# Edge-tile gathers into a ring, a joint output stage and moved zeroing in a four-layer graph network

### What does this kernel compute?

```python
# layer 1: two rounds of 8-head attention over the edges (src -> dst)
# layer 2: filtered convolution, 64 wide
h = (x @ W_node_to_message.T) @ W_lin1.T
C = 0.5 * (jnp.cos(edge_weight * (PI / 5.0)) + 1.0)
m = h[src] * ((edge_attr_12 @ W_radial_to_message.T) * C[:, None])
agg = segment_sum(m, dst)
x = layernorm(x + (agg @ W_lin2.T + b_lin2) @ W_message_to_node.T)
# layer 3: one table of 256-wide rows for each of 8 relations
hW = einsum('nd,rde->rne', x, weight)
m = segment_sum(hW[edge_type_8, src], dst)
x = layernorm(x + x @ sl_w.T + sl_b + m / max(deg, 1))
# layer 4: gated messages, scattered by src with indirect writes that add into tables in memory
```

### What was edited?

The pass over slots now gathers per edge tile: 98 groups of 8 tiles instead of 104 groups of 8 slots. Rows of tile t land in a ring of 80 places (10 groups), and TensorE reads the place that a register (`tring`) names; the convolution keeps 5 gather buffers and rings its messages, the relation pass rings the gathered rows. Source rows, relation rows and weights by edge tile are made in the index stage, stored and loaded back before the convolution. The filter inputs of a group now come in one DMA instead of 8. The two output stages are one, `phase_conv_rel`, in which the projection of the next chunk of 5 node tiles is interleaved with the relation products of the current one. The tables are zeroed from SyncE's queue during the relation pass.

```diff
@@ new constants @@
+RING = 10
+LAG = RING - NT // GROUP - 1
+NTG = TP // GROUP
@@ phase_index @@
-                for a in range(6):
-                    dve.wait_ge(moved, a + 1)
-                    nc.vector.tensor_copy(slot[:, a, :].rearrange("p (h s) -> p h s", h=2), psum[a % 2][:, :, 0:SH]).then_inc(taken, 1)
-                dve.wait_ge(taken, 6)
+                for i, a in enumerate(SLOT_ROWS):
+                    dve.wait_ge(moved, i + 1)
+                    nc.vector.tensor_copy(slot[:, i, :].rearrange("p (h s) -> p h s", h=2), psum[i % 2][:, :, 0:SH]).then_inc(taken, 1)
+                for k, to in enumerate((src_tile, rel_tile, w_tile)):
...
+                ch.link(nc.vector.tensor_copy(ring_i[:], ring[:, 0, :]))
...
+                act.dma_start(d.src_tile, src_tile[:]).then_inc(tiles_stored, 16)
...
@@ phase_attention @@
-                if l == 1:
-
-                    for k in range(K_ACC):
-                        act.dma_start(d.acc[k].rearrange("(c p) k -> p c k", p=P), m.zeros[:].unsqueeze(1).to_broadcast([P, NT + 1, D + 1])).then_inc(acc_zeroed, 16)
...
@@ phase_sum_messages becomes phase_conv_messages @@
-                        for j in range(GROUP):
-                            sp.dma_start(attr[b][:, j, :], d.attr12_T[:, bass.ds(ts[j] * P, P)]).then_inc(attr_ready[b], 16)
+                    sp.dma_start(attr[r % 2][:], d.attr12_T[:, bass.ds(g * (GROUP * P), GROUP * P)]).then_inc(attr_ready[r % 2], 16)
...
+                def sums(g, r, it):
+                    b = r % 2
+                    pe.load(regs, m.tring[0:1, bass.ds(g * GROUP, GROUP)])
+                    ts = [pe.snap(t, min_val=0, max_val=RING * GROUP - 1) for t in regs]
...
+                        ins = nc.tensor.matmul(psO[b][j // (GROUP // 2)][:, j % (GROUP // 2), :], hot[b][:, j, :], msg[:, bass.ds(ts[j] * K, K)], start=True, stop=True)
...
@@ and phase_rel_messages @@
+                def gather(g, r, turn):
+                    if not (isinstance(g, int) and g < RING):
+
+                        pool.wait_ge(o_ready, (g - LAG) * PART + 1)
...
+                with sp.Fori(0, NT + 1) as it:
+                    sp.wait_ge(hot_ready, it * 2 + 1)
+                    for k in range(K_ACC):
+                        sp.dma_start(d.acc[k][bass.ds(it * P, P), :], m.zeros[:]).then_inc(acc_zeroed, 16)
...
+                        ins = nc.tensor.matmul(psO[q][j % PER // (PER // 2)][:, j % (PER // 2), :], hot[b][:, j, :], x[:, bass.ds(ts[j] * D, D)], start=True, stop=True)
...
@@ phase_conv_rel, in place of phase_conv_out and phase_rel_tables: TensorE's order @@
+                        pair(n, q, 0)
+                        if conv:
+                            conv_turn((c + 1) * CT + conv[0], parity(1 - b, conv[0]))
+                        pair(n, q, 1)
+                        if conv:
+                            conv_out((c + 1) * CT + conv[0], parity(1 - b, conv[0]))
+                        if t < CT - 1:
+                            turn(n + 1, b, t + 1)
+                        pair(n, q, 2)
...
```

More of the change, by code:

```diff
@@ L83 @@
 K_ACC = 4
+RING = 10
+LAG = RING - NT // GROUP - 1
+NTG = TP // GROUP
+assert TP % GROUP == 0 and (RING * GROUP - (NT - 1) - GROUP + 1) // GROUP == LAG and LAG >= 2 and RING % 4 == 2
 assert GROUP % K_ACC == 0
@@ L183, in phase_index @@
         sel = sb("sel", [TCP, TCH, S])
-        slot = sb("slot", [P, 6, S])
+        slot = sb("slot", [P, 5, S])
+        src_tile = sb("src_tile", [P, TP], I32)
+        rel_tile = sb("rel_tile", [P, TP], I32)
+        w_tile = sb("w_tile", [P, TP])
+        ring = sb("ring", [1, 3, S])
+        ring_i = sb("ring_i", [1, S], I32)
         qrow = sb("qrow", [1, 3, S])
@@ new lines, in _ @@
+                W = RING * GROUP
+                ch.do(nc.vector.tensor_scalar(ring[:, 0, :], slot[0:1, 4, :], float(W // 2), 1.0 / W, ALU.subtract, ALU.mult))
+                ch.do(nc.vector.tensor_scalar(m.first[:, 0:S], slot[:, 3, :], m.is_p0[:, 0:1], None, ALU.max))
+                ch.link(nc.vector.tensor_tensor(tmp[:], m.iota[:], slot[:, 4, :], ALU.subtract))
+                ch.link(nc.vector.tensor_copy(ring_i[:], ring[:, 0, :]))
+                ch.link(nc.vector.tensor_copy(ring[:, 0, :], ring_i[:]))
@@ new lines, in _ @@
+                ch.link(nc.vector.scalar_tensor_tensor(out=ring[:, 0, :], in0=ring[:, 0, :], scalar=-float(W), in1=slot[0:1, 4, :], op0=ALU.mult, op1=ALU.add))
+                ch.do(nc.vector.tensor_scalar(ring[:, 1, :], ring[:, 0, :], 0.0, float(W), ALU.is_lt, ALU.mult))
+                ch.link(nc.vector.tensor_scalar(ring[:, 2, :], ring[:, 0, :], float(W), -float(W), ALU.is_ge, ALU.mult))
+                ch.link(nc.vector.tensor_tensor(ring[:, 1, :], ring[:, 1, :], ring[:, 2, :], ALU.add))
@@ L265, in _ @@
+                ch.link(nc.vector.tensor_tensor(ring[:, 0, :], ring[:, 0, :], ring[:, 1, :], ALU.add))
+                ch.do(nc.vector.tensor_copy(m.tring[:, 0:S], ring[:, 0, :]))
                 ch.do(nc.vector.tensor_copy(m.nrow[:, 0:S], tmp[0:1, :]))
@@ L300, in _ @@
                 pe.wait_ge(tiles_ready, 1)
-                for a in range(6):
-                    if a >= 2:
-                        pe.wait_ge(taken, a - 1)
+                for i, a in enumerate(SLOT_ROWS):
+                    if i >= 2:
+                        pe.wait_ge(taken, i - 1)
                     for h in range(2):
                         for c in range(TCH):
-                            ins = nc.tensor.matmul(psum[a % 2][:, h, 0:SH], rows[:, a, c, :], sel[:, c, h * SH:(h + 1) * SH], start=(c == 0), stop=(c == TCH - 1))
+                            ins = nc.tensor.matmul(psum[i % 2][:, h, 0:SH], rows[:, a, c, :], sel[:, c, h * SH:(h + 1) * SH], start=(c == 0), stop=(c == TCH - 1))
+                    ins.then_inc(moved, 1)
+                for k in range(3):
+                    i = 5 + k
+                    pe.wait_ge(taken, i - 1)
+                    for c in range(TCH):
+                        ins = nc.tensor.matmul(psum[i % 2][:, c // 4, c % 4 * TCP:(c % 4 + 1) * TCP], rows[:, 1 + k, c, :], m.ident[0:TCP, 0:TCP], start=True, stop=True)
                     ins.then_inc(moved, 1)
@@ L1624, in _, with tile_turns, phase_conv_messages @@
                 nc.scalar.activation(r[:], u[:], ACT.Sin).then_inc(sin_ready, 1)
[L1627 to L1635, removed]
+def tile_turns(eng, body, start):
+    for r in range(start * RING):
+        body(r, r % RING, r // RING)
+    with eng.Fori(start, NTG // RING) as it:
+        for r in range(RING):
+            body(it * RING + r, r, it)
+    for r in range(NTG % RING):
+        body(NTG - NTG % RING + r, r, NTG // RING)
+def phase_conv_messages(nc, m, d, sem):
+    K = FILT + 1
+    SETS_X = RING // 2
+    x_ready = [sem(f"rows_gathered{b}") for b in range(SETS_X)]
     idx_ready = sem("index_ready")
@@ L1670, in _ @@
             def _(pool):
[L1671 to L1677, removed]
+                def gather(g, r, turn):
+                    b = r % SETS_X
+                    if isinstance(g, int) and g < SETS_X:
+                        pool.wait_ge(zeroed, 2)
                     else:
-                        pool.wait_ge(zeroed, 2)
+                        pool.wait_ge(prod_ready, g - SETS_X + 3)
                     pool.wait_ge(idx_ready, g + 1)
@@ L1682, in gather @@
                     for j in range(GROUP):
-                        pool.indirect_dma_start(x[b][:, j, 0:WIDE], None, table,
+                        pool.indirect_dma_start(x[b][:, j, :], None, d.conv_table[:, :],
                                                 bass.IndirectOffsetOnAxis(ap=idx[b][:, j:j + 1], axis=0)).then_inc(x_ready[b], 16)
[L1685 to L1702, removed]
-                        for j in range(GROUP):
-                            sp.dma_start(attr[b][:, j, :], d.attr12_T[:, bass.ds(ts[j] * P, P)]).then_inc(attr_ready[b], 16)
-                    with sp.Fori(0, NG // 2) as it:
-                        for b in range(2):
-                            load_attr(it * 2 + b, b, it)
+                tile_turns(pool, gather, 1)
@@ L1721, in filters @@
                     ins.then_inc(f_ready, 1)
[L1723 to L1738, removed]
@@ new lines, in _ @@
+                filters(0, 0, 0)
+                with pe.Fori(0, NG // RING - 1) as it:
+                    for r in range(RING):
+                        g = it * RING + r
+                        filters(g + 1, r + 1, it * (RING // 2) + (r + 1) // 2)
+                        sums(g, r, it)
+                for g in range(NG - NG % RING - RING, NG):
+                    if g + 1 < NTG:
+                        filters(g + 1, (g + 1) % RING, (g + 1) // 2)
+                    sums(g, g % RING, g // RING)
@@ L1751, in _, with index @@
+                pe.wait_ge(o_ready, NG)
             @block.scalar
             def _(act):
-                for b in range(SETS):
-                    nc.scalar.copy(idx[b][:], slot_rows[:, b * GROUP:(b + 1) * GROUP]).then_inc(idx_ready, 1)
```

(163 more changed lines are left out.)

569 lines of the change are left out of this document (322 added, 247 removed).

### Where does the old version spend its time?

One profiled execution on the slowest core, in us unless ns is written; L12 is line 12 of the kernel. 1 busy time (PEld: TensorE's weight loads), 2 busy tenths in 40 slices (PEclk: granted clock), 3 DMA queues, 4 the chain that ended last, 5 costly groups with the idle time before them and its releaser, 6 DMA issues. The chain is left out here.

```text
span 8449.0 us, 113470 instructions
## 1 busy us (share of the span) xinstructions
PE 5866.6 (69%) x22996; PEld 3965.8 (47%) x23153; DVE 4655.9 (55%) x9526; ACT 2321.9 (27%) x7224; POOL 4556.4 (54%) x4186
## 2 busy tenths in 40 slices
PE   4548999776999886667777789655556666666640
PEld 2135555445555553466666444344444433443320
DVE  4327777766777776744444321344445544444438
ACT  0236666413666651200000111000001222222221
POOL 0037777401777760067777100377774688888870
PEclk7579999878999997655555589877777788888875
DMA  1384544314454541311111233333333466666665
GB/s 37 96 238 135 136 135 135 87 37 141 137 136 134 136 116 33 92 37 31 31 31 31 62 125 137 112 104 104 104 104 111 53 68 68 69 68 68 69 83 166
DMA packets 578153, 801.89 MB, mean 95 GB/s; under 512 B 100093, under 2 KB 453710, under 8 KB 576719
## 3 DMA queue, kind: packets, MB, share of 16 engines
q0 software_dynamic: 269760, 484.09, 28.5%
q1 hardware_dynamic: 281230, 290.19, 11.2%
q10 hardware_dynamic: 27092, 26.85, 1.2%
HBM read 545.48 MB, written 255.28 MB: 95 GB/s over the span
## 5 line engine op out<-in xcount | busy, mean ns | idle before, releaser
L612 POOL DMA_INDIRECT at_x<-table,at_idx x1664 | 1586.8, 954 | 1540.8 <-ACT at_idx L729 993.4
L2283 POOL DMA_INDIRECT acc<-sc_rows,sc_idx x832 | 1354.0, 1627 | 298.4 <-DMA acc<-sc_rows,sc_idx 186.0
L1683 POOL DMA_INDIRECT rel_x<-rel_table,rel_idx x832 | 792.6, 953 | 961.6 <-DVE rel_sums L1764 708.3
L1683 POOL DMA_INDIRECT conv_x<-conv_table,conv_idx x832 | 804.3, 967 | 755.1 <-DVE conv_msg L1767 501.9
L687 PE MATMUL at_psO<-at_x,at_main 128*128 128x273 f32 x3328 | 1008.6, 426 | 176.8 <-DVE agg L883 176.5
L1736 PE MATMUL rel_psO<-rel_x,rel_hot 128*128 128x256 f32 x1664 | 608.2, 545 | 465.2 <-DMA rel_x<-rel_table,rel_idx 383.5
L2323 PE MATMUL sc_psR<-gated,sc_pick 128*128 x1664 | 600.4, 458 | 444.3 <-ACTq L2361 441.4
L687 PEld LDWEIGHTS at_psO<-at_x,at_main 128*128 128x128 f32 x3328 | 583.5, 194 | 554.4 <-issue 447.9
L883 DVE TENSOR_TENSOR agg<-agg,at_psO 128x273 f32 x1664 | 725.4, 436 | 205.2 <-DVE agg L883 174.2
L1736 PEld LDWEIGHTS rel_psO<-rel_x,rel_hot 128*128 128x128 f32 x1664 | 465.0, 286 | 608.8 <-issue 482.2
L2323 PEld LDWEIGHTS sc_psR<-gated,sc_pick 128*128 128x128 f32 x1664 | 303.3, 215 | 739.3 <-issue 728.8
(11 more groups left out here) (414 smaller groups left out, 9277.7 us busy)
## 6 DMA issues: line engine op xcount, KB each, us to landing
at_place<-places SPq DMA_DIRECT2D x208, 256.0 KB, 3.6
rel_table<-rt_rows SPq DMA_DIRECT2D x50, 1024.0 KB
at_x<-table,at_idx POOLq DMA_INDIRECT x1664
acc<-zeros ACTq DMA_DIRECT2D x4, 6553.5 KB, 57.1
la_t<-acc SPq DMA_DIRECT2D x40, 642.5 KB
conv_attr<-in_attr_T SPq DMA_DIRECT2D x832, 6.0 KB
conv_x<-conv_table,conv_idx POOLq DMA_INDIRECT x832, 2.4
rel_x<-rel_table,rel_idx POOLq DMA_INDIRECT x832, 2.8
```

The source lines that it names most:

```text
L612: pool.indirect_dma_start(x[b][:, j, 0:TABW], None, d.table[0:NR, :], bass.IndirectOffsetOnAxis(ap=idx[b][:, j:j + 1], axis=0)).then_inc(x ...
L1683: pool.indirect_dma_start(x[b][:, j, 0:WIDE], None, table, bass.IndirectOffsetOnAxis(ap=idx[b][:, j:j + 1], axis=0)).then_inc(x_ready[b], 16)
L2283: pool.indirect_dma_start(d.acc[k][0:NR + P, :], bass.IndirectOffsetOnAxis(ap=idx[b][:, j:j + 1], axis=0), rows[b % 2][:, j, :], None, com ...
```

### What were the times without the change?

| what | value |
|---|---|
| time, median of 3 runs (range) | 8455.46 us (8445.83 to 8460.39) |
| the profiled execution: time, span | 8450.63 us, 8449.0 us |
| busy in the span: TensorE, VectorE, ScalarE, GpSimd | 5866.6, 4655.9, 2321.9, 4556.4 us |
| granted TensorE clock, mean | 0.786 |
| bytes moved by DMA | 801.89 MB |

### What did the forecast say?

Four places each had their own limit: ScalarE's zeroing issues, GpSimd's gathers, TensorE in the output stages, added index and cutoff work. Terms: -62 - 30 - 24 - 13 - 110 + 15 = -224 us, so 8232 us, range 8160 to 8325.

### What happened to the run time?

Faster: a run takes 3.1% less time than it did.

The changed kernel takes 8196.88 us (median of 8 runs, 8175.82 to 8210.24); the kernel before, in runs beside it, 8457.93 us (median of 8). The ratio is 0.9689, 95% interval 0.9675 to 0.9703: 263 us, 3.1% faster. The forecast was 224 us; the measured time lies inside the forecast range.

What follows compares the result with a forecast made beforehand.

Steps and rivals of the forecast that it cites:

- Joint stage: Output stages: at full clock the projection's 168 us of TensorE time shrink to about 93; joint stage 585 us, 110 less.
- Zeroing: First attention layer: without zeroing transfers ahead of the index copies, gathers start about 62 us earlier.
- Gather passes: Convolution and relation pass: fewer gathers, less six groups no longer hidden, save 30 and 24 us; earlier relation gathers some 13.
- Index and cutoff: Index and cutoff stages: edge-tile rows, ring numbers and their trip through memory add about 15 us.
- The way to a slower kernel: Convolution: register work of 0.7 us per slot tile makes TensorE the limit, 1350 us, kernel near 8560; slower: chance 0.05.

### Why was the prediction right?

It forecast 8232 us, 8160 to 8325; measured were 8197. The main cause of the gain is the joint output stage: put alone into the kernel before, it made it 115 us faster (ratio 0.9864, 0.9837 to 0.9892). Next come the zeroing taken off ScalarE's queue, 72 us as a second step, and the ring passes with the earlier start of the relation gathers, 76 us. The times give each of these steps only within 20 to 30 us; the traces give 117, 75 to 80 and 79 us.

**Joint stage: forecast 110 us less, measured 117.** The step said that the projection's 168 us of half-clock TensorE time shrink to 93, so 516 us of work remain, and fill and stalls bring the stage to 585 us. Counted to the same end, the first relation gather, it took 581.1 us with the joint stage alone, where gathers still wait for the zeroed sums. The size was right by luck, by two errors that cancel. TensorE's work fell only to 545 us, from 591, and not to 516: at the full clock a projection instruction took 0.455 us against 0.71, or 0.64 of its time, where the forecast scaled it by 0.55. The rest of the stage, in which TensorE is idle, was 36 us up to the first relation gather (16 in the stage itself, 20 behind it), where the forecast allowed 69. So 46 us of the gain are busy time, for the most part the projection's clock, and 71 are idle time filled (87 us before, 16 after, up to the last copy of the products). In the kernel before, the idle time was waits between dependent steps: TensorE on ScalarE's copies of the sums in the projection (34 us), on the copy of each transposed node tile (36 us), and on the load of the first tile at the boundary (19 us). That it was not the store and load of the rows between the stages was shown by leaving both out, but for the first tiles' load: 675.3 us against 678.6, ratio 0.9994. Why the projection runs at the full clock between relation products is not settled: with 100 more matmuls in the separate stage, busy for 200 of 226 us, it stayed at 0.50.

**Zeroing: forecast 62 us, measured 75.** The mechanism was right, the size too small: from the first zeroing issue at 464.5 us to the first gather at 539.3 are 74.8 us, and the forecast took only 62 of them as gained, without saying what the other 12 were. In this layer gathers start 1.2 us after the index copies, which now come at once. With the zeroing moved as a second step on top of the joint stage, first gathers went from 547.0 to 467.0 us and the kernel gained another 72 us. It costs nothing where it now runs: relation gathers took 1044.7 us beside it and 1044.9 without. In the first attention layer, issued in 204 small transfers from SyncE, it did not lengthen the gathers either (1066.2 us, against 1065.9); the whole kernel was then 16 us slower by the ratio, with intervals that overlap. What cost 75 us was a queue held by four issues of 6,528 rows each, ahead of work that all the rest waited for. Whether the queue was making descriptors or waiting for earlier transfers was not tested, but the trace speaks for the second: the first issue took 0.45 us, the others up to 26.9; the DMA engines were busy throughout at 308 GB/s, and one table's 6.7 MB at that rate are 22 us by my estimate. So the memory traffic is not ruled out as the cause within that burst, only the traffic spread over a pass.

**Gather passes: forecast 30 us in the convolution, 24 in the relation pass and 13 from relation gathers that need not wait for the zeroing of the sums; measured 36.5, 23.2 and 13.4.** Both passes are set by GpSimd's issue of gathers, one in 1.26 to 1.27 us, whether a row is 256 bytes (convolution) or 1 KB (relations), so 48 fewer save 65 and 60 us. What follows the last gather is no longer hidden, and grew by 28 and 37 us, as the estimates of 5 and 6 us for each of six groups said; behind the last gather VectorE is the limit, at 6.03 us a group of the relation pass. The convolution's surplus of 6 us is mostly that four more us were saved by gathers that came a little closer together, which is within the spread of the traces (the 832 gathers took 1056.6 to 1063.2 us, the 784 took 991.7 to 997.5).

**Index and cutoff: forecast 15 us more, measured nothing above the spread.** The forecast added 15 us for making, storing and loading back the rows by edge tile. The ring numbers and per-tile rows cost the index stage nothing that shows (SyncE's first load of the attention layer was issued at 464.2 us before and at 463.2 after), and between the second layer's last gather and the first convolution gather, where they are loaded back, the two traces differ by 3.7 us (502.8 and 506.5). That stretch took 486.5 to 515.5 us in the five traces without the load and 489.9 to 520.4 in the three with it, so a cost of 4 us cannot be told from none.

**The way to a slower kernel** was given a chance of 0.05: TensorE's register work, at 0.7 us per slot tile, would have made the convolution TensorE-bound and the kernel 8560 us. It did not happen. With the loads and register addresses replaced by fixed places the ratio stayed at 0.9689, and the passes took 1037.2 and 1034.8 us, against 1031.5 and 1033.0. TensorE had the room: it is busy 7.2 us of every 10.1 us group in the convolution.

Of the 39 us between forecast (224) and outcome (263) the two traces give 28: 13 zeroing, 11 index and cutoff, 7 output stages, 6 convolution, less 9 us that the stages behind the relation pass took longer (1995.6 to 2002.6 us in the five traces whose relation pass gathers per slot, 2004.2 to 2009.9 in the three with the ring). The rest is within the spread of the runs. Why the end takes longer was not tested.

### What carries over to other kernels?

Cut both traces at the same events, first gather and last add of each pass: the pieces add up exactly, and stages that run the same instructions show the spread that is not the change's (here 23 us). A gather pass bound by the issue of gathers gains its issue time for each one dropped, less the work that was hidden behind it and now stands at its end; count both. Two stages bound by the same engine are worth joining for the idle time of both, and bulk initialization belongs in small pieces on a queue with nothing urgent behind it.

### What did the runs show of the hardware?

- Four DMAs that each zero 51 x 128 rows of 1,028 bytes held ScalarE's queue for 73.6 us in the trace before, at 308 GB/s, and for 80.7 us at 279 GB/s in that with the joint stage alone; 204 DMAs of 128 rows took 0.39 us of SyncE's queue each (median).
- A gather of 128 rows cost GpSimd 0.953 us and came every 1.26 to 1.27 us, at 256 bytes a row (DMA engines busy for 14% of their time) as at 1 KB (36% and 51%). In the attention layer it came every 1.28 us, with DMA engines at 50% as at 65%.
- TensorE's clock stayed at 0.50 (1.2 GHz) for 180 us of the projection stage at 146 us busy, its last 14 us without a gap (4863 to 4877 us), and also at 200 us busy of 226 with 100 more matmuls. It rose to 1.00 (2.4 GHz) in the joint stage within 46 us of its start, where relation products left no gap (21.0 of 21.0 us busy). The Trainium skill, TensorE: Matmul & The Clock Gate, What's actually happening, says that the chip sets the clock by how busy the engine has been; the run with the added matmuls shows that being busy for most of a stage does not bring the full clock by itself.
